# Biases of two projections as extra fp32 matmuls, without GpSimd sums, and new order tables, in a two-layer transformer kernel

## The chip, the cores and the metric

The kernel runs on the eight cores of one Trainium2 chip. Every core runs the same program on two of sixteen sequences, and the cores exchange nothing. The time is the device time of the slowest core, in microseconds (us). A core has five engines: TensorE (PE, with its weight loads as PEld), VectorE (DVE), ScalarE (ACT), GpSimd (POOL) and SyncE (SP), which only issues transfers here.

## The reference

The input x has 16 sequences of 256 tokens and 256 features; 16 heads of 16. Two conditioned blocks follow each other:

```python
# layer 0: four vectors of shift and scale come from time_emb by two small matmuls
h = rmsnorm(x, g1) * (1 + scale1) + shift1
x = x + attention_with_rope(h) @ w_ao + b_ao
h = rmsnorm(x, g2) * (1 + scale2) + shift2
x = x + swiglu(h @ w_fc + b_fc) @ w_fo + b_fo
# layer 1: shifts, scales and gates come from silu(c) @ ada_w.T + ada_b
h = layernorm(x) * (1 + scale1) + shift1
x = x + gate1 * (masked_attention(h) @ proj_w.T + proj_b)
h = layernorm(x) * (1 + scale2) + shift2
x = x + gate2 * (gelu(h @ fc1_w.T + fc1_b) @ fc2_w.T + fc2_b)
```

All arithmetic that the outputs depend on is fp32, apart from the queries and keys, which are split in fp16 parts.

## The kernel before

Everything lives in on-chip memory after the first 50 us. A core's work is cut into *streams*, each for one layer and one sequence: `a` (normalization, qkv, rotation, scores for the softmax maxima), `b` (exponentials, values, heads, output projection, residual), `f` and `g` (feed-forward; `g` is the last one, layer 1, sequence 1), and `c` (conditioning vectors, and matmuls without use that keep TensorE active, called `warm`). A step is written `a01.qkv.2`: stream a, layer 0, sequence 1, kind qkv, number 2. `b00.proj.0` is the output projection of the first 128 tokens of sequence 0 in layer 0.

The order of steps on each engine is written out by hand in four tables, `ORDER["PE"]`, `["DVE"]`, `["ACT"]` and `["Pool"]`. Each engine walks through its table (`steps`), and a step waits on semaphores for what it needs. So an engine's order is fixed, and a step that waits holds up all that stands behind it on its engine. SP loads the inputs in a fixed order, then sends the gates to DRAM and loads them back on all partitions, then writes the four output blocks.

Streams overlap: while `b` of one sequence does its exponentials, `a` of the next computes scores and `f` of the former its matmuls. The steps that join them are these:

- `stats`, `pow`, `rstd`, `norm`: VectorE takes mean and variance of the residual stream, GpSimd raises to the power -1/2 (line 397), VectorE refines the result by one step of iteration (lines 623, 624, 626) and multiplies (lines 634, 636). Then TensorE turns the normalized rows (`turn_x`, line 830), and ScalarE and VectorE apply scale and shift (`h`).
- `heads`, `on`, `on_turn`, `o`, `proj`, `res`: from the values to the projected output and the residual.
- `fc`, `hid`, `fo`, `res`: the feed-forward. `fo` accumulates eight matmuls of 256 columns for each half of the tokens.

Biases of the output projection and the second feed-forward layer enter through `xb`. GpSimd adds the block's input and the bias (in layer 1: gate times bias) into `xb[s]` (line 424), in each of eight uses, and the residual adds the product to it (`residual`, lines 651 and 655). The bias of layer 0 is a row copied to all partitions by the host (`b_row`, 256 KB). For layer 1, VectorE multiplies the gates by the biases (line 590), and the product travels with the gates.

The bias of qkv is added in another way already: a matmul of 64 rows whose stationary operand is one column of `sel`, repeated (`qkv`, in the function `accumulate`, line 839). The fp32 matmuls of the kernel show up in the trace as two records each.

Of the kernel before, what the change touches and what calls it, by code (L numbers as in the profile page):

```python
# [56 lines left out]
def scored(n):  # L57
# [11 lines left out]
        c00.ada.11 a00.score.2 a00.score.3 c00.warm.0 a00.score.4 c00.warm.0 a00.score.5 c00.warm.0
        a00.turn.4 c00.warm.0 c00.warm.0 a00.score.6 b00.st.0 a00.score.7 b00.st.1 a00.score.8 c00.warm.0  # L70
        a00.score.9 b00.st.2 a00.turn.5 b00.st.3 a00.score.10 a00.score.11 b00.st.4 b00.st.5 a00.score.12
        a00.score.13 b00.values.0 a00.turn.6 a00.score.14 b00.st.6 a00.score.15 b00.st.7 b00.st.8 b00.st.9
        a00.turn.7 b00.values.1 b00.st.10 b00.st.11 c00.gates.0 b00.st.12 b00.st.13 b00.values.2 b00.st.14
# [974 lines left out]
```

## Time and profile before

| | us |
|---|---|
| median of 3 runs | 251.62 (251.58 to 251.85) |
| the profiled execution | 250.25 |
| span of its slowest core (core 3) | 248.5 |
| spans of all cores | 245.2 to 248.5 |
| TensorE busy | 220.6 (89%) |
| VectorE busy | 142.7 (57%) |
| ScalarE busy | 105.5 (42%) |
| GpSimd busy | 30.6 (12%) |

The span runs from the first to the last instruction of one core; the time contains also what lies around it, 1.75 us here. TensorE's busy time is modelled by the profiler and includes the `warm` matmuls. "Idle before" is the time that an engine stood still ahead of an instruction, and the name behind it is what ended that. PEclk is the granted clock of TensorE as a share of 2.4 GHz; 0.50 is the lower of its two levels.

### The profile page before, as it was taken

What the parts mean: (1) busy time and instruction counts of PE and PEld (TensorE: products, weight loads), DVE (VectorE), ACT (ScalarE), POOL (GpSimd) and SP (SyncE); (2) the same over time, 40 slices, a digit from 0 to 9 for tenths busy, and PEclk for the clock granted to TensorE, in tenths of its full rate; (3) what the DMA queues carried; (4) which work ended last, traced back from release to release, by engine and by line L of the source; (5) the groups of instructions that cost most, each with busy time, mean ns of one, the idle gap of its engine ahead of it and who ended that gap; (6) DMA issues with size and microseconds to landing.
All of it is one profiled execution on the core that took longest, in us unless ns stands there. A gap on an engine that the chain in (4) does not pass through costs nothing.

```text
span 248.5 us, 3548 instructions; the slowest of 8 cores (245.2 to 248.5 us)
## 1 busy us (share of the span) xinstructions
PE 220.6 (89%) x1348; PEld 140.6 (57%) x1348; DVE 142.7 (57%) x359; ACT 105.5 (42%) x203; POOL 30.6 (12%) x38
## 2 busy tenths in 40 slices
PE   8799999988958999995998999869998979877985
PEld 2593794334636766753646777623455336655863
DVE  5170457793677786506584877670349960786272
ACT  2001241675225375371245343162672685820480
POOL 6050800010630000003030000050000100022000
PEclk9855975699997999999799999995999799999999
DMA  5999997004100000000000000000000000000001
GB/s 71 307 297 315 278 344 218 4 0 119 54 1 0 0 3 0 3 1 0 0 3 0 0 0 3 0 0 0 3 3 0 3 0 3 0 0 21 21 3 42
DMA packets 7314, 13.15 MB, mean 53 GB/s; under 512 B 1272, under 2 KB 4860, under 8 KB 7298
## 3 DMA queue, kind: packets, MB, share of 16 engines
q1 hardware_dynamic: 7298, 12.93, 17.5%
q8 instruction: 11, 0.18, 0.3%
q14 instruction: 5, 0.04, 0.1%
HBM read 12.40 MB, written 0.53 MB: 52 GB/s over the span
## 4 chain that ended last, share of the span: by engine, by line
issue 46%; PE 32%; DVE 8%; ACT 4%; POOL 4%; DMA 3%; SPq 1%; POOLq 0%; ACTq 0%
PE pS L839 8%; DMA rope_s<-in_t 3%; PE pV L927 3%; PE pX L779 3%; DVE neg_max L727 3%; PE pF L803 2%; PE pX L915 2%; PE pF L786 2%; PE pT L839 2%; PE pS L887 2%; PE pX L984 2%; POOL xb L424 1%; PE pF L976 1%; ACT probs L495 1%; PE pS L900 1%
## 5 line engine op out<-in xcount | busy, mean ns | idle before, releaser
L495 ACT ACTIVATE probs<-pX 128x512 f32<-128x512 f32 x64 | 36.4, 598 | 17.7 <-PE pX L915 17.5
L839 PE MATMUL pF<-h_f,w_fc 128*128 128x256 f32 x160 | 39.5, 391 | 0.0
L727 DVE TENSOR_REDUCE neg_max<-pS 128x2 f32<-128x512 f32 x44 | 29.6, 686 | 7.4 <-PE pS L900 5.0
L839 PEld LDWEIGHTS pF<-h_f,w_fc 128*128 128x128 f32 x160 | 28.8, 189 | 7.2 <-issue 3.2
L915 PE MATMUL pX<-qT,kT 64*128 64x256 f16 x128 | 21.7, 289 | 3.6 <-ACT probs L495 2.0
L976 PE MATMUL pF<-w_fo,hidden 128*128 128x256 f32 x96 | 22.7, 386 | 1.7 <-DVE hidden L766 1.7
L976 PEld LDWEIGHTS pF<-w_fo,hidden 128*128 128x128 f32 x96 | 17.5, 190 | 5.5 <-issue 3.3
L397 POOL TENSOR_TENSOR rs_a<-rs_a,minus_half 128x2 f32<-128x2 f32 x5 | 3.9, 777 | 133.3 <-DVE rs_a L616 133.3
L927 PE MATMUL pV<-probs,v_ones 128*32 128x256 f32 x256 | 18.9, 416 | 0.7 <-ACT probs L495 0.7
L839 PE MATMUL pS<-w_qkv,h_a 128*128 128x512 f32 x32 | 18.6, 710 | 0.0
L900 PE MATMUL pS<-kT,qT 64*128 64x256 f16 x88 | 16.3, 298 | 2.4 <-ACT qT L489 1.8
L915 PEld LDWEIGHTS pX<-qT,kT 64*128 64x128 f16 x128 | 6.9, 97 | 17.9 <-ACT probs L495 7.5
L508 ACT ACTIVATE hidden<-pF,half_gate_b 128x256 f32<-128x256 f32 x16 | 7.6, 473 | 20.0 <-PE pF L839 20.0
L727 DVE TENSOR_REDUCE neg_max<-pT 128x2 f32<-128x512 f32 x20 | 13.7, 683 | 2.6 <-PE pS L900 2.5
L786 PE MATMUL pF<-idle 128*128 128x512 f16 x32 | 13.8, 562 | 1.0 <-DVE idle L534 1.0
L489 ACT ACTIVATE qT<-pT 128x512 f16<-128x512 f16 (+1 forms) x12 | 8.9, 745 | 8.4 <-PE pT L887 8.4
L927 PEld LDWEIGHTS pV<-probs,v_ones 128*32 128x32 f32 x256 | 7.0, 115 | 7.9 <-issue 3.7
L435 POOL TENSOR_TENSOR rope_s<-qk,rope 128x256 f32<-128x256 f32 x8 | 8.6, 1099 | 16.9 <-ACT qk L458 16.9
L454 ACT ACTIVATE h_a<-pS,mods 128x256 f32<-128x256 f32 x5 | 2.8, 564 | 18.5 <-PE pS L830 18.5
L839 PEld LDWEIGHTS pS<-w_qkv,h_a 128*128 128x128 f32 x32 | 6.4, 222 | 7.3 <-issue 7.3
L752 DVE SCALAR_TENSOR_TENSOR hidden<-hidden,xs 128x256 f32<-128x256 f32 x16 | 6.8, 423 | 6.2 <-ACT xs L510 6.2
L689 DVE TENSOR_TENSOR rope_c<-qk,rope 128x512 f32<-128x512 f32 x4 | 2.8, 693 | 12.5 <-ACT qk L458 12.5
(153 smaller groups left out, 356.7 us busy)
## 6 DMA issues: line engine op xcount, KB each, us to landing
w_fc<-in_fc SPq DMA_DIRECT2D x6, 512.0 KB, 13.4
w_fo<-in_fo SPq DMA_DIRECT2D x2, 1024.0 KB, 15.9
w_qkv<-in_qkv SPq DMA_DIRECT2D x4, 384.0 KB, 11.6
hidden<-in_ada SPq DMA_DIRECT2D x1, 1536.0 KB, 13.2
gate<-gates_dram SPq DMA_DIRECT2D x2, 512.0 KB, 4.9
probs<-in_t SPq DMA_DIRECT2D x1, 512.0 KB, 6.1
rope_c<-in_t SPq DMA_DIRECT2D x1, 512.0 KB, 7.2
rope_s<-in_t SPq DMA_DIRECT2D x1, 512.0 KB, 8.4
```

Source lines behind the costliest of these rows:

```text
L435: pool.tensor_tensor(dst[:, :, :, e], xp[:, :, :, 1 - e], sin, ALU.mult).then_inc(sem("a_sin"), 1)
L489: act.activation(dst, src, ACT.Copy).then_inc(sem(f"a_keep{n}"), 1)
L495: act.activation(probs[:, n % PRING].rearrange("p k t -> p (k t)"), pX[n % 2][:, :], ACT.Exp, scale=SCALE).then_inc(sem("b_exp"), 1)
L508: act.activation(work[stream][:, n % 2, 0:TOK], fc_bank[stream][n % 2][:, TOK:2 * TOK], ACT.Tanh, scale=0.5, bias=half_gate_b[:, n:n + 1]) ...
L727: dve.tensor_reduce(neg_max[:, t, 2 * p + e:2 * p + e + 3:2], tiles(use_bank(("score", n))[:, :]), AX.X, ALU.max, negate=True).then_inc(se ...
L779: ins = pe.matmul(dst[:, m * SEQS:(m + 1) * SEQS], w[k][:, m * P:(m + 1) * P], vec[:, k], start=(k == 0), stop=(k == KT - 1))
L786: pe.matmul(pF[1][:, :], idle[:], idle[:].unsqueeze(1).to_broadcast([P, 4, P]), start=True, stop=True)
L839: ins = pe.matmul(dst, l, r, start=(n == 0), stop=(n == len(pairs) - 1))
L900: ins = pe.matmul(use_bank(("score", n))[:, i * TOK:(i + 1) * TOK], qT[s][rows, p + i, t * P:(t + 1) * P], kT[s][rows, p + i], start=True, ...
L915: ins = pe.matmul(pX[n % 2][:, k * TOK:(k + 1) * TOK], kT[s][rows, n // 2, k * P:(k + 1) * P], qT[s][rows, n // 2], start=True, stop=True)
L927: ins = pe.matmul(pV[32 * j:32 * j + 32, (n % 2) * TOK:(n % 2 + 1) * TOK], v_ones[s][:, k, h], probs[:, h % PRING, k], start=(k == 0), sto ...
L976: ins = pe.matmul(pF[t][:, 0:D], hid["f"][:, k, t * P:(t + 1) * P], weights["fo", layer][:, k], start=(k == 0), stop=(k == HT - 1))
```

## The change

- `b_row` holds the biases of both layers in partition 0, zero elsewhere. GpSimd clears it first, and SP loads 2 KB for each layer into partition 0.
- `proj` and `fo` start each accumulation with one more fp32 matmul of 256 columns. Its stationary operand is the first column of the identity, repeated 128 times (for `fo`, that column doubled, since the residual halves the product), and its moving operand is `b_row`. There are two such matmuls per `proj` and two per `fo`, and four of each pair.
- All eight `xb` steps and the `xb` buffers are gone. The residual reads the block's input directly; in layer 1 the gate multiplies product and bias together. The gates that travel shrink to half.
- All four order tables are laid out anew. The steps are the same ones except for `xb`.

```diff
     "PE": """
-        c00.warm.0 c00.warm.0 c00.warm.0 c00.warm.0 c00.warm.0 c00.warm.0 c00.warm.0 c00.warm.0 c00.warm.0
-        c00.warm.0 c00.warm.0 c00.warm.0 c00.t1.0 c00.warm.0 c00.warm.0 c00.warm.0 c00.warm.0 c00.t2.0
-        c00.t2.1 a00.turn_x.0 c00.warm.0 c00.warm.0 c00.warm.0 c00.warm.0 a00.qkv.0 a00.qkv.1 c00.ada.0
...
-        a01.turn_x.0 b00.st.15 b00.values.3 a01.qkv.0 b00.heads.0 a01.qkv.1 b00.on_turn.0 b00.on_turn.1
-        a01.qkv.2 b00.proj.0 b00.proj.1 a01.qkv.3 c00.warm.0 c00.warm.0 c00.warm.0 a01.turn.0 c00.warm.0
-        c00.warm.0 f00.turn_x.0 a01.turn.1 a01.turn.2 a01.turn.3 a01.score.0 a01.score.1 f00.fc.0
...
-        b01.st.14 b01.st.15 f00.fo.3 b01.values.3 b01.heads.0 b01.on_turn.0 a10.turn_x.0 b01.on_turn.1
-        b01.proj.0 b01.proj.1 a10.qkv.0 a10.qkv.1 a10.qkv.2 a10.qkv.3 a10.turn.0 f01.turn_x.0 a10.turn.1
...
-        b10.st.3 a10.turn.7 b10.st.4 b10.st.5 b10.values.0 b10.st.6 b10.st.7 a11.turn_x.0 b10.st.8 b10.st.9
...
-        b11.proj.0 b11.proj.1 f10.fo.0 f10.fo.1 g11.turn_x.0 f10.fo.2 f10.fo.3 g11.fc.0 g11.fc.1 g11.fc.2
+        c00.t1.0 c00.warm.0 c00.warm.0 c00.warm.0 c00.warm.0 c00.warm.0 c00.warm.0 c00.warm.0 c00.warm.0
+        c00.warm.0 c00.warm.0 c00.warm.0 c00.warm.0 c00.t2.0 c00.warm.0 a00.turn_x.0 c00.t2.1 a00.qkv.0
+        a00.qkv.1 a00.qkv.2 a00.qkv.3 c00.ada.0 c00.ada.1 c00.ada.2 c00.warm.0 c00.warm.0 c00.warm.0
...
+        a01.turn_x.0 b00.values.3 a01.qkv.0 b00.heads.0 a01.qkv.1 b00.on_turn.0 c00.warm.0 c00.warm.0
+        b00.on_turn.1 b00.proj.0 b00.proj.1 c00.warm.0 c00.warm.0 a01.qkv.2 a01.qkv.3 c00.warm.0 c00.warm.0
+        c00.warm.0 c00.warm.0 f00.turn_x.0 a01.turn.0 f00.fc.0 f00.fc.1 a01.turn.1 a01.turn.2 a01.turn.3
...
+        b01.values.1 a01.score.14 a01.score.15 b01.st.10 b01.st.11 f00.fo.2 a01.turn.7 f00.fo.3 b01.st.12
+        b01.st.13 b01.values.2 b01.st.14 b01.st.15 b01.values.3 a10.turn_x.0 b01.heads.0 a10.qkv.0
+        b01.on_turn.0 b01.on_turn.1 b01.proj.0 b01.proj.1 a10.qkv.1 a10.qkv.2 a10.qkv.3 f01.turn_x.0
...
+        a10.score.14 a10.score.15 b10.st.4 f01.fo.3 b10.st.5 b10.values.0 b10.st.6 b10.st.7 a10.turn.7
+        b10.st.8 b10.st.9 b10.values.1 a11.turn_x.0 b10.st.10 b10.st.11 a11.qkv.0 a11.qkv.1 b10.st.12
...
+        f10.fc.3 b11.on_turn.0 b11.on_turn.1 b11.proj.0 b11.proj.1 f10.fo.0 f10.fo.1 f10.fo.2 g11.turn_x.0
...
     "DVE": """
...
-        f10.hid.0 f10.hid.1 b11.on.0 b11.on.1 f10.arg.2 f10.arg.3 b11.res.0 b11.res.1 f10.hid.2 g11.stats.0
-        f10.hid.3 g11.rstd.0 g11.norm.0 g11.norm.1 g11.h.1 f10.res.0 f10.res.1
-        g11.arg.0 g11.arg.1 g11.hid.0 g11.hid.1 g11.arg.2 g11.arg.3 g11.hid.2 g11.hid.3 g11.res.0 g11.res.1
+        f10.h.1 f10.arg.0 f10.arg.1 f10.hid.0 f10.hid.1 b11.on.0 b11.on.1 f10.arg.2 f10.arg.3 f10.hid.2
+        b11.res.0 f10.hid.3 b11.res.1 g11.stats.0 g11.rstd.0 g11.norm.0 g11.norm.1 g11.h.1 g11.arg.0
+        g11.arg.1 g11.hid.0 g11.hid.1 g11.arg.2 g11.arg.3 g11.hid.2 f10.res.0 g11.hid.3 f10.res.1 g11.res.0
+        g11.res.1
...
     "Pool": """
-        a00.pow.0 c00.bias.0 a00.sin.0 a00.sin.1 b00.xb.0 
-        a01.pow.0 a01.sin.0 a01.sin.1 f00.pow.0 f00.xb.0 a10.pow.0
-        b01.xb.0 f01.pow.0 f01.xb.0 a11.pow.0 b10.xb.0 b11.xb.0 f10.pow.0 g11.pow.0 g11.xb.0
-        f10.xb.0
+        c00.bias.0 a00.pow.0 a00.sin.0 a00.sin.1 a01.pow.0 a01.sin.0 a01.sin.1 f00.pow.0 a10.pow.0 f01.pow.0
+        a11.pow.0 f10.pow.0 g11.pow.0
...
-            sp.wait_ge(sem("bias_cleared"), 1)
+            sp.wait_ge(sem("bias_cleared"), 2)
...
-            load(by_gate[:, 1], a["gate_b"].rearrange("s (l d) -> s l d", l=2), "gate_bias_in")
-            load(b_row[:], a["b_row"], "rows_in")
+            for layer, name in enumerate(("b_row", "gate_b")):
+                load(b_row[0:1, layer].rearrange("p l d -> p (l d)"), a[name][0:1], "rows_in")
...
             pool.memset(bias32[:], 0.0).then_inc(sem("bias_cleared"), 1)
+            pool.memset(b_row[:], 0.0).then_inc(sem("bias_cleared"), 1)
...
+            pool.tensor_tensor(twice[:], id32[:, 0:1], id32[:, 0:1], ALU.add).then_inc(sem("twice_made"), 1)
...
-                    pool.tensor_tensor(xb[s][:], src[:], over_tiles(bias), ALU.add).then_inc(
-                        sem(f"{stream}_xb"), 1)
...
-                    dve.tensor_copy(by_gate[:, 0], tiles(pF[0][0:SEQS, :])).then_inc(sem("gates_made"), 1)
-                    dve.wait_ge(sem("gates_made"), 1)
-                    dve.tensor_tensor(by_gate[:, 1], by_gate[:, 0], by_gate[:, 1], ALU.mult).then_inc(
-                        sem("gates_made"), 1)
+                    dve.tensor_copy(gates[:], pF[0][0:SEQS, :]).then_inc(sem("gates_made"), 1)
...
-                dve.scalar_tensor_tensor(out=dst, in0=total, scalar=scale, in1=xb[s][:, t], op0=ALU.mult,
+                dve.scalar_tensor_tensor(out=dst, in0=total, scalar=scale, in1=x_in, op0=ALU.mult,
...
                     pe.wait_ge(sem("b_o"), TT * job + n + 1)
-                    ins = accumulate(proj_bank[n][:, 0:D],
+                    ins = accumulate(proj_bank[n][:, 0:D], [(id32[:, 0:1].to_broadcast([P, P]), b_row[:, layer, 0])] +
                                      [(o32[:, k, n * P:(n + 1) * P], weights["ao", layer][:, k]) for k in range(KT)])
...
                     pe.wait_ge(sem("f_hid"), fc_base(job) + FC_STEPS[layer] - (n == 0))
+                    if half == 0:
+                        pe.matmul(pF[t][:, 0:D], twice[:].to_broadcast([P, P]), b_row[:, layer, 1], start=True, stop=False)
...
                     pe.wait_ge(sem("g_hid"), n + 1)
                     for t in range(TT):
+                        if n == 0:
+                            pe.matmul(pX[t][:, 0:D], twice[:].to_broadcast([P, P]), b_row[:, layer, 1], start=True, stop=False)
```

## Rows read from the trace of the kernel before

**Rows 1.** The page: TensorE's busy time, and its granted clock in 40 slices

```profile
PE 220.6 (89%) x1348; PEld 140.6 (57%) x1348; DVE 142.7 (57%) x359; ACT 105.5 (42%) x203; POOL 30.6 (12%) x38
...
PEclk9855975699997999999799999995999799999999
```

**Rows 2.** TensorE by window: window, us, busy (records), PEclk, DMA, GB/s

```profile
11.00:24.00 13.00, 12.87 (x45) 0.50 0.99 307
71.00:80.00 9.00, 5.02 (x44) 0.81 0.00 1
80.00:113.00 33.00, 33.00 (x220) 1.00 0.00 1
114.00:124.00 10.00, 7.03 (x30) 0.83 0.00 0
161.00:176.00 15.00, 11.97 (x65) 0.77 0.00 0
219.00:227.00 8.00, 4.61 (x23) 1.00 0.00 0
```

**Rows 3.** Timeline, seam I: start, duration, engine, line, [idle before <- releaser]

```profile
72.08 1.43 DVE L710 TENSOR_TENSOR q_rows<-rope_c,q_rows 128x256 f16<-128x256 f32 x1 [0.82 <-ACT k_rows L480]
73.43 0.41 DVE L710 TENSOR_TENSOR k_rows<-rope_c,k_rows 128x256 f16<-128x256 f32 x1
...
73.90 0.62 PE L887 MATMUL pS<-id,k_rows 128*128 128x128 f16 x8 [2.88 <-DVE k_rows L710]
```

**Rows 4.** Timeline, seam II

```profile
115.72 1.21 DVE L623 TENSOR_TENSOR rs_a<-rs_a 128x2 f32<-128x2 f32 x1 [0.81 <-POOL rs_a L397]
...
118.14 0.44 PE L945 MATMUL pV<-id,oT 128*128 128x128 f32 x2 [2.09 <-DVE oT L744]
```

**Rows 5.** Timeline, seam III

```profile
163.08 1.23 DVE L623 TENSOR_TENSOR rs_a<-rs_a 128x2 f32<-128x2 f32 x1 [0.81 <-POOL rs_a L397]
...
164.34 1.18 DVE L624 SCALAR_TENSOR_TENSOR rs_a<-rs_a 128x2 f32<-128x2 f32 x1
...
166.31 0.78 PE L830 MATMUL pS<-id,xn_a 128*128 128x128 f32 x4 [1.84 <-DVE xn_a L636]
```

**Rows 6.** Timeline, the tail seam and the last matmuls

```profile
222.92 1.22 DVE L623 TENSOR_TENSOR rs_a<-rs_a 128x2 f32<-128x2 f32 x1 [0.58 <-POOL rs_a L397]
...
225.39 0.16 DVE L626 SCALAR_TENSOR_TENSOR rs_a<-rs_a 128x2 f32<-128x2 f32 x1
...
226.15 0.78 PE L830 MATMUL pS<-id,xn_a 128*128 128x128 f32 x4 [1.72 <-DVE xn_a L636]
...
241.70 3.72 PE L984 MATMUL pX<-w_fo,probs 128*128 128x256 f32 x16 [0.57 <-DVE probs L766]
```

**Rows 7.** Groups by line and form: busy us, mean ns, idle before

```profile
L976 PEld LDWEIGHTS pF<-w_fo,hidden 128*128 128x128 f32 x96 | 17.5, 190 | 5.5 <-issue 3.3
...
L424 POOL TENSOR_TENSOR xb<-x,b_row 128x512 f32<-128x512 f32 x4 | 5.1, 1264 | 0.0
...
L590 DVE TENSOR_TENSOR gates<-gates 2x512 f32<-2x512 f32 x1 | 0.7, 681 | 0.0
```

**Rows 8.** The chain that ended last: start, us, what, records

```profile
11.19 6.96 PE pX L779 x32
...
19.37 1.71 PE pF L786 x4
...
226.93 3.46 PE pF L976 x16
```

**Rows 9.** Timeline, the prologue: warm matmuls, t1, and the qkv bias on GpSimd

```profile
0.99 5.30 PE L786 MATMUL pF<-idle 128*128 128x512 f16 x12 [0.99 <-DVE idle L534]
7.94 1.92 PE L779 MATMUL pX<-cond,probs 128*128 128x2 f32 x16 [1.65 <-DMA probs<-in_t]
...
15.13 0.82 POOL L401 CAST bias<-bias 64x768 f16<-64x768 f32 x1
...
16.02 1.63 POOL L403 TENSOR_TENSOR bias<-bias 32x768 f16<-32x768 f32 x1
```

More of the change, by code:

```diff
@@ L69 @@
[L69 to L73, printed above, removed]
@@ L99 @@
+        f10.turn_x.0 b11.st.8 a11.score.15 b11.st.9 b11.values.1 b11.st.10 b11.st.11 a11.turn.7 f10.fc.0
+        b11.st.12 b11.st.13 b11.values.2 b11.st.14 b11.st.15 f10.fc.1 b11.values.3 f10.fc.2 b11.heads.0
+        f10.fc.3 b11.on_turn.0 b11.on_turn.1 b11.proj.0 b11.proj.1 f10.fo.0 f10.fo.1 f10.fo.2 g11.turn_x.0
+        f10.fo.3 g11.fc.0 g11.fc.1 g11.fc.2 g11.fc.3 g11.fo.0 g11.fo.1 g11.fo.2 g11.fo.3
     """,
     "DVE": """
-        c00.silu.0 c00.t1b.0 c00.t1act.0 a00.stats.0 a00.rstd.0 a00.norm.0 c00.mods0.0 a00.norm.1
@@ new lines @@
+        a00.smax.0 a00.smax.1 a00.smax.2 a00.smax.3 a00.slots.0 a00.smax.4 a00.smax.5 a00.smax.6 a00.smax.7
+        a00.slots.1 a00.smax.8 a00.smax.9 a00.smax.10 a00.smax.11 a00.slots.2 a00.smax.12 a00.smax.13
+        a00.smax.14 c00.mods1.0 a00.smax.15 a00.slots.3 a01.stats.0 a01.rstd.0 a01.norm.0 a01.norm.1 a01.h.1
+        a01.cos.0 b00.on.0 c00.gates.0 b00.on.1 a01.cos.1 a01.qkr.0 b00.res.0 b00.res.1 f00.stats.0
+        f00.rstd.0 f00.norm.0 f00.norm.1 a01.rows.0 f00.h.1 a01.qkr.1 a01.rows.1 f00.silu.0 f00.hid.0
@@ new lines @@
+        f00.silu.1 f00.hid.1 a01.keep.1 a01.keep.3 a01.smax.0 a01.smax.1 f00.silu.2 f00.hid.2 a01.smax.2
+        a01.smax.3 f00.silu.3 a01.slots.0 f00.hid.3 a01.smax.4 f00.silu.4 f00.hid.4 a01.smax.5 a01.smax.6
+        a01.smax.7 f00.silu.5 a01.slots.1 f00.hid.5 a01.smax.8 a01.smax.9 f00.silu.6 f00.hid.6 a01.smax.10
+        a01.smax.11 a01.slots.2 f00.silu.7 f00.hid.7 a01.smax.12 a01.smax.13 a01.smax.14 a01.smax.15
+        a01.slots.3 f00.res.0 f00.res.1 a10.stats.0 a10.rstd.0 a10.norm.0 a10.norm.1 a10.h.1 b01.on.0
@@ new lines @@
+        b01.on.1 a10.rows.0 b01.res.0 b01.res.1 f01.stats.0 f01.rstd.0 f01.norm.0 f01.norm.1 a10.rows.1
+        f01.h.1 f01.silu.0 f01.hid.0 f01.silu.1 f01.hid.1 a10.keep.1 a10.keep.3 f01.silu.2 f01.hid.2
+        a10.smax.0 f01.silu.3 f01.hid.3 a10.smax.1 a10.smax.2 f01.silu.4 f01.hid.4 a10.smax.3 f01.silu.5
+        a10.slots.0 f01.hid.5 a10.smax.4 a10.smax.5 f01.silu.6 f01.hid.6 a10.smax.6 a10.smax.7 a10.slots.1
+        a10.smax.8 f01.silu.7 f01.hid.7 a10.smax.9 a10.smax.10 a10.smax.11 a10.slots.2 a10.smax.12
@@ new lines @@
+        a00.keep.4 b00.exp.0 b00.exp.1 b00.exp.2 a00.keep.5 b00.exp.3 b00.exp.4 b00.exp.5 b00.exp.6
+        a00.keep.6 b00.exp.7 b00.exp.8 b00.exp.9 b00.evict.0 b00.exp.10 a00.keep.7 b00.exp.11 b00.exp.12
+        b00.exp.13 b00.exp.14 b00.exp.15 a01.h.0 b00.evict.1 a01.qk.0 b00.o.0 a01.qk.1 b00.o.1 a01.v.0
+        a01.hi.0 f00.h.0 a01.hi.1 a01.keep.0 f00.tanh.0 f00.tanh.1 a01.keep.2 f00.tanh.2 f00.tanh.3
+        f00.tanh.4 a01.keep.4 f00.tanh.5 b01.exp.0 b01.exp.1 f00.tanh.6 b01.exp.2 a01.keep.5 b01.exp.3
@@ new lines @@
+        f00.tanh.7 b01.exp.4 b01.exp.5 b01.exp.6 a01.keep.6 b01.exp.7 b01.exp.8 b01.exp.9 b01.evict.0
+        b01.exp.10 a01.keep.7 b01.exp.11 b01.exp.12 b01.exp.13 b01.exp.14 b01.exp.15 b01.evict.1 a10.h.0
+        b01.o.0 b01.o.1 a10.hi.0 a10.hi.1 a10.v.0 f01.h.0 a10.keep.0 f01.tanh.0 a10.keep.2 f01.tanh.1
+        f01.tanh.2 f01.tanh.3 f01.tanh.4 f01.tanh.5 a10.keep.4 f01.tanh.6 f01.tanh.7 b10.exp.0 b10.exp.1
+        a10.keep.5 b10.exp.2 a10.keep.6 b10.exp.3 b10.exp.4 b10.exp.5 b10.exp.6 b10.exp.7 b10.exp.8
```

146 lines of the change are left out of this document (53 added, 93 removed).

## The prediction

> **What bounds the kernel now.** I read the page first. TensorE is busy for 89% of the span, and the line of its granted clock dips below full speed in several places [rows 1]. The reader should see two things in it: TensorE is the engine with the most work, and yet it has stretches at half speed. The windows then separate two kinds of stage. From 80 to 113 us TensorE is busy in all 33.0 us at full clock [rows 2]: there its own work is all that counts. Between such stages, where one sequence's attention ends and the next normalization starts, it waits. I call these places seams, and the timeline shows four: 71 to 80 us (seam I), 114 to 124 (II), 161 to 176 (III) and 219 to 227 (the tail seam). In their windows TensorE is idle for 9.00 - 5.02 = 3.98, 10.00 - 7.03 = 2.97, 15.00 - 11.97 = 3.03 and 8.00 - 4.61 = 3.39 us, together 13.4 us. At the first three the clock also falls, from 2.4 to 1.2 GHz, after the wait. The mean clocks of 0.81, 0.83 and 0.77 mean 0.19x9 + 0.17x10 + 0.23x15 = 6.9 us of TensorE time lost [rows 2]. So the seams hold 20.3 us.
>
> **What makes the seams long.** In each, a GpSimd sum of input and bias (line 424) starts right behind the power that the normalization needs, and the next VectorE instruction stretches. At seam I the subtraction of line 710 takes 1.43 us where the same form takes 0.41 next, while TensorE waits 2.88 us for it [rows 3]: 1.0 us too much. At II line 623 takes 1.21 us on two elements per partition [rows 4]; line 626, the same size, takes 0.16 at another place [rows 6]: 1.05 too much, in front of a wait of 2.09. At III two sums run back to back, and lines 623 and 624 take 1.23 and 1.18 us [rows 5], 2.1 too much in front of a wait of 1.84. The tail seam again has two sums and line 623 at 1.22, in front of a wait of 1.72 [rows 6]; I take 2.1 too much there as well. TensorE can get back no more than it waited: 1.0 + 1.05 + 1.84 + 1.72 = 5.6 us.
>
> The Trainium skill, page "SBUF — State Buffer", section "Who interferes with whom", says that a VectorE instruction with two SBUF inputs competes with a GpSimd instruction that reads SBUF. By that rule all eight sums, some 10.1 us, could be VectorE time won; counted so, the sum below would be 4.5 us lower. The rows let me count only what TensorE waited for.
>
> **The change, part by part.**
>
> *Removed: eight GpSimd sums*, 1.26 us each [rows 7]. GpSimd is mostly idle, so its own 10.1 us are worth nothing; what they held up is worth 5.6 us. Also worth nothing are one VectorE multiplication for the gates (0.68 us [rows 7], under TensorE work; if that cover were gone, 0.68), half of the gate transfer and most of a 256 KB bias transfer, long before their use.
>
> *Added: sixteen fp32 matmuls*, two per projection and two per second feed-forward layer, four times each. One is two records of 128x256. Sixteen such records take 3.46 us in the chain, so eight matmuls, 0.433 each [rows 8]; sixteen cost 6.9 us. They are issued behind the waits for their data (`b_o`, `f_hid`, `g_hid`), so none of them fills such a wait. Only the last two, in stream g, find cover: TensorE waits 0.57 us there for the third hidden block before its last sixteen records [rows 6]. I charge 6.3 us. Bounds: 6.0 if both are covered; and if a weight load did not lie beside the matmuls, 0.19 more for each of 32 records [rows 7], 13 us. I take the low side, since the 3.46 us of the row nearest to it already contain sixteen such loads.
>
> *Added on GpSimd*: a memset ahead of the identity and one tiny sum. SP now waits for that memset before it loads the qkv bias, with rope, ada, x1 and all later weights queued behind. Eight DMA issues stand before this wait and outlast the memsets, so I take 0; without this cover all of those loads would be late by the memset, under 1 us.
>
> *The order tables.* The steps are the same but for the eight sums, and all warm matmuls stay. What moves:
> - Seam I: b00.proj goes ahead of a01.qkv.2 and .3, four warms follow, and f00's turned rows and first two fc steps go ahead of a01's turns. The statistics of f00 now run under the two qkv steps.
> - Seam II: f00.fo.3 goes ahead of four st and two values steps, so the statistics of a10 have those over them; a10.turn_x goes ahead of b01.heads, and a10.qkv.0 lies between heads and the turns of its result. It has four times the columns of a 256-column matmul, 4x0.433 = 1.7 us, against a wait of 2.09 us that also contained the stretched instruction.
> - Seam III: a11.turn_x goes behind st.9 and values.1, so more work lies over its statistics.
> - Tail: f10.fo.2 goes ahead of g11.turn_x, f10.hid.2 ahead of the residuals. The residuals of f10 move behind g11.hid.2 on VectorE. They delay g11.hid.3 by two instructions, which g11.fo.2 on TensorE covers. Two output transfers behind them on SP come later, but still before the last ones.
>
> Besides the 5.6 us, 13.4 - 5.6 = 7.8 us of idle time and 6.9 us of low clock can be won: 14.7 us. Each seam gets something to do, but VectorE and ScalarE pace III and the tail, and a moved step often only moves the wait. I take half, 7.3 us, with 0 and 14.7 as the ends.
>
> *The prologue.* Now twelve warm matmuls run while t1's weights arrive; they take 5.30 us. t1 then takes 1.92 us for 16 records, 0.12 each [rows 9], and later t2 takes 6.96 us for 32, 0.22 each [rows 8], in a window whose granted clock is 0.50 [rows 2]. The clock line reads 9 in the first slice [rows 1], yet the warms' pitch there, 5.30/12 = 0.44, is the one they have later in the window of clock 0.50, 1.71/4 = 0.43 [rows 8]; so I read the first twelve as run at 1.2 GHz, and t1 behind them at 2.4. In the new table t1 comes first, onto an engine that has done nothing, and the twelve warms follow. So t1 should take 0.22x16 = 3.5 us, 1.6 more, and the warms end near 7.9 + 3.5 + 5.3 = 16.7 us. There t2 may run at 0.12. Further, GpSimd does the qkv bias (0.82 + 1.63 us [rows 9]) before the first power instead of after it, so turn_x may be about 1 us late. Against this, t2.1 now lies behind turn_x, and the first qkv step could start at full clock. I take +1.0 us, between -0.7 and +3.7 (t2 and the first qkv step at the low level).
>
> The Trainium skill, page "TensorE: Matmul & The Clock Gate", section "What's actually happening", says that the array starts throttled and that activity releases it. By that rule moving the warms behind t1 is a loss, and the sum would be up to 2.7 us higher. The trace agrees in the pitch of the first warms.
>
> **The sum**, against the profiled execution's own 250.25 us (a span of 248.5 and 1.75 around it): 250.25 + 6.3 (matmuls) - 5.6 (held by GpSimd) - 7.3 (rest of the seams) + 1.0 (prologue) = 244.65 us. The median of the runs is 251.62, 1.37 above the profiled one, so I expect 246.0 us.
>
> **Rivals.**
> - *Only the GpSimd part comes back* (slower). TensorE is full from 80 to 113 us, the matmuls land there in full, and the new order shifts waits to other places: 250.25 + 6.3 - 5.6 + 1.0 + 1.37 = 253.3 us. It decides as soon as less than 1.7 of the 14.7 us is won. For it: steps that are moved ahead delay others. Against it: more than half of the idle time at the seams has nothing but order behind it.
> - *Everything is won*: 14.7 instead of 7.3, 238.6 us. For it: the low clock follows the waits, so removing one removes the other. Against it: VectorE and ScalarE keep their own work at III and the tail.
> - *Cold prologue*: +3.7 instead of +1.0, 248.7 us. For it: the pitch of the first warms. Against it: t2's weights arrive late anyway.
> - *The change moves nothing*: the attention chain of VectorE and ScalarE sets the pace, hides the matmuls and eats the gains; about 251.6 us. Against it: TensorE's full window [rows 2].
>
> **Chances.** Main case 0.48, everything won 0.15, cold prologue 0.15, nothing moves 0.05, slower rival 0.17. The likeliest case alone spans 243.5 to 249 us. With no more than 0.2 outside, the range is 240.0 to 253.0 us. About 0.2% (0.5 us) is what a measurement of this kernel can tell from no change. Faster by more than that 0.76, within it 0.06, slower 0.18.
>
> **What would show it.** No GpSimd sum, and the VectorE lines of the rstd near 0.16 us at every use. 32 more TensorE records at a pitch of 0.22 us. Idle time at the seams near half of 13.4 us, and a clock that stays up after seams II and III. t1 near 3.5 us, and the first qkv step between 21 and 22.5 us. The prediction is wrong if the full stages lengthen while the seams stay as they are, or if score and exp steps find new waits of several microseconds.

## The result, and the profile after: slower, by a clock level that the prediction did not have

The changed kernel took 255.39 us (median of 4 executions, 255.01 to 256.04) against 251.6 us (251.48 to 251.85) for the kernel before, a ratio of 1.0152 with an interval of 1.0128 to 1.0175. It is slower by 1.5%, and the time lies above the predicted range. In all four executions four or eight cores have a mean granted clock of 0.84 to 0.86, where the free ones have 0.95 to 0.97. The profile shows what lies behind it: from about 80 us on these cores work at a granted clock of 0.81, which no core of the kernel before does in its profile.

The first view of the profiled execution is its cores: span and mean granted clock of each.

```profile
core 0: 229.4 us, clock 0.962
core 1: 230.8 us, clock 0.956
core 2: 251.7 us, clock 0.855
core 3: 251.1 us, clock 0.855
core 4: 228.8 us, clock 0.962
core 5: 231.2 us, clock 0.954
core 6: 253.0 us, clock 0.843
core 7: 253.8 us, clock 0.843
```

The same program runs 22 us apart on cores 2, 3, 6 and 7 and on the other four. Half of the chip finishes at 229 to 231 us, 14 us or more ahead of every core of the kernel before (245.2 to 248.5 us there); the other half needs 251 to 254, and the slowest core is the metric. In the execution of 256.04 us all eight cores had a mean clock of 0.84 to 0.86.

The page of the slowest core answers to [rows 1]:

```profile
PE 233.5 (92%) x1380; PEld 154.3 (61%) x1380; DVE 131.1 (52%) x358; ACT 105.7 (42%) x203; POOL 21.4 (8%) x32
...
PEclk9995798589999888888888888888888888888899
```

TensorE has its 32 new records, GpSimd is down from 30.6 to 21.4 us, and the clock reads 8 from the 14th slice to the 38th. Before, no run of eights stands there. The windows show the level (window, us, busy and records, PEclk, DMA share, GB/s); first core 7:

```profile
84.00:88.00 4.00, 4.00 (x22) 0.81 0.02 4
120.00:124.00 4.00, 4.00 (x16) 0.81 0.00 0
232.00:236.00 4.00, 4.00 (x19) 0.81 0.01 4
236.00:240.00 4.00, 4.00 (x18) 0.88 0.00 0
240.00:244.00 4.00, 3.89 (x18) 1.00 0.00 0
```

and core 0 of the same execution:

```profile
84.00:88.00 4.00, 4.00 (x25) 1.00 0.01 4
120.00:124.00 4.00, 4.00 (x15) 1.00 0.00 0
```

Both are busy for the whole window, so this is no fall after a wait, as those at the seams before [rows 2] are, and 0.81 is neither of the two levels, 1.2 and 2.4 GHz, that the prediction worked with. On core 2 the fall can be dated, and the timelines (start, duration, engine, line, what) show its price in one form of matmul, first core 2 and then core 0:

```profile
78.00:79.00 1.00, 1.00 (x14) 1.00 0.00 0
79.00:80.00 1.00, 1.00 (x18) 0.83 0.00 0
80.00:81.00 1.00, 1.00 (x6) 0.81 0.00 0
```

```profile
74.87 3.69 PE L813 MATMUL pF<-h_f,w_fc 128*128 128x256 f32 x16
...
79.85 2.34 PE L813 MATMUL pF<-h_f,w_fc 128*128 128x256 f32 x8
```

```profile
83.09 1.99 PE L813 MATMUL pF<-h_f,w_fc 128*128 128x256 f32 x8
```

The first feed-forward stage, `f00.fc`, starts at 74.9 us on core 2; the level comes in at 79.1. Eight such records take 2.34 us at 0.81, and 1.95 to 1.99 us at full clock. On core 7 the level comes in at 81.1 and full clock is back at 238.7 us, while its TensorE is still busy. So the level lasts for 158 us, in which 0.19 x 158 = 30 us of TensorE's work is displaced; 22 us of it reach the end. Where the other 8 us go was not tried; waits that shrink are the likely place.

### The profile page after: what moved, and what is told of

It reads as the page before. It is cut to its first block, busy times and chain, and to the rows that moved or that the text cites. A ratio compares the mean times of both kernels' runs of the same rounds, so it can differ in the third digit from the quotient of the medians.

```text
span 253.8 us, 3587 instructions; the slowest of 8 cores (228.8 to 253.8 us)
## 1 busy us (share of the span) xinstructions
PE 233.5 (92%) x1380; PEld 154.3 (61%) x1380; DVE 131.1 (52%) x358; ACT 105.7 (42%) x203; POOL 21.4 (8%) x32
## 4 chain that ended last, share of the span: by engine, by line
PE 81%; ACT 6%; DMA 3%; DVE 3%; issue 2%; SPq 2%; POOL 1%; ACTq 0%; DVEq 0%; POOLq 0%
PE pF L813 17%; PE pS L813 10%; PE pF L956 10%; PE pV L901 8%; PE pX L889 5%; PE pT L813 4%; DMA bias<-in_b_qkv 3%; PE pS L874 3%; PE pS L861 3%; PE pX L966 3%; PE pX L813 3%; PE pV L813 2%; ACT probs L472 2%; SPq L318 2%; PE pX L913 2%
## 5 line engine op out<-in xcount | busy, mean ns | idle before, releaser
L813 PE MATMUL pF<-h_f,w_fc 128*128 128x256 f32 x160 | 45.4, 439 | 0.0
L813 PEld LDWEIGHTS pF<-h_f,w_fc 128*128 128x128 f32 x160 | 33.5, 219 | 7.0 <-issue 1.5
L701 DVE TENSOR_REDUCE neg_max<-pS 128x2 f32<-128x512 f32 x44 | 29.5, 684 | 11.9 <-PE pS L874 8.6
L956 PE MATMUL pF<-w_fo,hidden 128*128 128x256 f32 x96 | 27.5, 440 | 0.0
L956 PEld LDWEIGHTS pF<-w_fo,hidden 128*128 128x128 f32 x96 | 20.9, 222 | 4.0 <-issue 0.5
L901 PE MATMUL pV<-probs,v_ones 128*32 128x256 f32 x256 | 20.3, 442 | 1.7 <-ACT probs L472 1.7
L889 PE MATMUL pX<-qT,kT 64*128 64x256 f16 x128 | 19.6, 307 | 1.8 <-ACT probs L472 1.3
L874 PE MATMUL pS<-kT,qT 64*128 64x256 f16 x88 | 17.5, 310 | 1.0 <-ACT qT L466 0.8
L466 ACT ACTIVATE qT<-pS 128x512 f16<-128x512 f16 x8 | 4.8, 598 | 15.7 <-PE pS L861 15.7
L753 PE MATMUL pX<-cond,probs 128*128 128x2 f32 x16 | 3.5, 353 | 7.9 <-DMA probs<-in_t 7.9
L760 PE MATMUL pF<-idle 128*128 128x512 f16 x32 | 10.7, 451 | 0.0
```

Of the source, the lines that this page charges most:

```text
L466: act.activation(dst, src, ACT.Copy).then_inc(sem(f"a_keep{n}"), 1)
L701: dve.tensor_reduce(neg_max[:, t, 2 * p + e:2 * p + e + 3:2], tiles(use_bank(("score", n))[:, :]), AX.X, ALU.max, negate=True).then_inc(se ...
L760: pe.matmul(pF[1][:, :], idle[:], idle[:].unsqueeze(1).to_broadcast([P, 4, P]), start=True, stop=True)
L813: ins = pe.matmul(dst, l, r, start=(n == 0), stop=(n == len(pairs) - 1))
L874: ins = pe.matmul(use_bank(("score", n))[:, i * TOK:(i + 1) * TOK], qT[s][rows, p + i, t * P:(t + 1) * P], kT[s][rows, p + i], start=True, ...
L889: ins = pe.matmul(pX[n % 2][:, k * TOK:(k + 1) * TOK], kT[s][rows, n // 2, k * P:(k + 1) * P], qT[s][rows, n // 2], start=True, stop=True)
```

## The experiments

**The theories.** One: the change is worth about what the sum said or more, and the level of 0.81 has taken it. Its rival: the change itself is worth nothing, and a part of it (bias matmuls, new order, prologue) costs what the sum put too low. Under the first lies a second question, what brings the level: the added matmuls, the denser order or a part of it, the data, or the chip and the moment. Runs of one set share a chip, and the kernel before was timed beside each set.

**First set (chip 8): the four corners of the change.** Before took 268.33 us here (268.16 to 269.46, 7 executions), 17 us more than on the chip of the comparison.

`old_order_bias_mm`: the changed kernel with the order tables of before, less their sums.

```diff
-        c00.t1.0 c00.warm.0 c00.warm.0 c00.warm.0 c00.warm.0 c00.warm.0 c00.warm.0 c00.warm.0 c00.warm.0
...
+        c00.warm.0 c00.warm.0 c00.warm.0 c00.warm.0 c00.warm.0 c00.warm.0 c00.warm.0 c00.warm.0 c00.warm.0
+        c00.warm.0 c00.warm.0 c00.warm.0 c00.t1.0 c00.warm.0 c00.warm.0 c00.warm.0 c00.warm.0 c00.t2.0
```

> The new arithmetic (sixteen bias matmuls, no GpSimd sums) in the order tables of before, less the xb steps. Theory A (TensorE filled more densely by the new order is granted 0.81 of its clock from about 80 us on): here the seams stay, so no 0.81; the sum of the prediction without its order terms holds, 6.3 - 5.6 = +0.7 us, 250 to 254 us in all. Theory B (the bias matmuls bring the 0.81 about): 0.81 appears on some cores and the time is 265 us or more.

Measured: 244.43, 265.85, 268.32 and 267.36 us. The 244.43 has all cores at a mean clock of 0.936 to 0.950; each of the others has one pair of cores at 0.82 to 0.83.

`new_order_no_bias`: the changed kernel without its sixteen bias matmuls. It leaves the biases of proj and fo out.

```diff
-                    ins = accumulate(proj_bank[n][:, 0:D], [(id32[:, 0:1].to_broadcast([P, P]), b_row[:, layer, 0])] +
+                    ins = accumulate(proj_bank[n][:, 0:D],
...
-                    if half == 0:
-                        pe.matmul(pF[t][:, 0:D], twice[:].to_broadcast([P, P]), b_row[:, layer, 1], start=True, stop=False)
```

> The changed kernel without its sixteen bias matmuls; the biases of the two projections are left out of the computation. Theory A: the 0.81 stays, since the order is what fills TensorE, and the time falls by the matmuls alone at that clock, 6.9/0.81 = 8 us or less, to 247 to 250 us; cores without the 0.81 near 223 us. Theory B: no core is granted 0.81, and the time is 223 to 228 us.

Measured: 230.5 us (229.99 to 230.96), no core at 0.81 in any of four executions.

`old_order_no_bias`: both edits; it leaves the same biases out.

> The order of before without GpSimd sums and without bias matmuls; the biases of the two projections are left out of the computation. It prices the GpSimd sums alone. The prediction's price: 5.6 us less than before, 246 us. If their removal also keeps the clock from falling to 0.5 behind seams II and III: up to 5 us more, 241 us. If it is worth nothing: 251.6 us. No core at 0.81.

Measured: 262.27, 258.99, 262.33 and 239.59 us. In the profiled 262.27 cores 0, 1, 4 and 5 have a mean clock of 0.82 to 0.83 and spans of 257 to 261 us, the other four 0.93 to 0.94 and 236 to 238 us.

`new_order_xb`: the kernel before with the new tables of TensorE, VectorE and ScalarE; GpSimd keeps its eight sums.

> The arithmetic of before (GpSimd sums, no bias matmuls) with the new tables of PE, DVE and ACT, and the GpSimd table of before. Theory A: some cores are granted 0.81 and reach 248 to 252 us, others lie near 225 to 230 us. Theory B (bias matmuls): no 0.81, and all cores lie at 225 to 232 us. If the GpSimd sums held up as much as predicted also in this order, the cores without 0.81 are about 5 us above those of the changed kernel less its 6.9 us of matmuls, 227 us.

Measured: 239.7 us (237.56 to 241.05), no core at 0.81 in four executions.

What follows: the rival falls. Without the level each part helps or costs as the sum has it by sign. On the level both theories of these expectations missed: it is no mark of the bias matmuls, and none of the denser order either. Here it came with the old order, in three of four executions with them and in three of four without, and not once in eight with the new order.

The 244.43 us show one thing more, as its trace has the old order, no sums and no level. Windows of core 7 around seams II and III, against 0.83 and 0.77 in [rows 2]:

```profile
108.00:124.00 16.00, 14.09 (x91) 1.00 0.00 1
152.00:172.00 20.00, 18.72 (x119) 1.00 0.00 1
```

So the low clock behind seams II and III goes with the sums alone, before any step is moved; only that of seam I stays (0.81 from 71 to 80 us, as before).

**Second set (chip 15; before 268.68 us, 266.79 to 269.75).** The changed kernel itself, and three with a part less: no proj matmuls, no fo matmuls, and no warm matmuls between `b00.on_turn.0` and `f00.turn_x.0`. The first two leave out those biases.

```diff
-        a01.turn_x.0 b00.values.3 a01.qkv.0 b00.heads.0 a01.qkv.1 b00.on_turn.0 c00.warm.0 c00.warm.0
-        b00.on_turn.1 b00.proj.0 b00.proj.1 c00.warm.0 c00.warm.0 a01.qkv.2 a01.qkv.3 c00.warm.0 c00.warm.0
-        c00.warm.0 c00.warm.0 f00.turn_x.0 a01.turn.0 f00.fc.0 f00.fc.1 a01.turn.1 a01.turn.2 a01.turn.3
+        a01.turn_x.0 b00.values.3 a01.qkv.0 b00.heads.0 a01.qkv.1 b00.on_turn.0
+        b00.on_turn.1 b00.proj.0 b00.proj.1 a01.qkv.2 a01.qkv.3
+        f00.turn_x.0 a01.turn.0 f00.fc.0 f00.fc.1 a01.turn.1 a01.turn.2 a01.turn.3
```

> The changed kernel as it is, beside the kernel before on the same chip. Three kernels near it (old order with bias matmuls, new order without them, new order with GpSimd sums) had executions without the 0.81 clock at 244, 230 and 240 us. Theory A (0.81 comes with the level of TensorE's load on several cores at once): most executions here have it, and take 253 to 257 us; one without it would take 231 to 234 us. Theory C (the 0.81 is a property of chip and moment): it appears in this kernel exactly when it appears in the kernel before.

> The changed kernel without the bias matmuls of proj; the bias of the two attention outputs is left out of the computation. Only these lie before 80 us, where the clock went to 0.81. If they bring it about, it is gone and the time is 229 to 231 us; if load in general does, it stays, at 249 to 253 us.

> The changed kernel without the bias matmuls of fo; the bias of the two feed-forward outputs is left out of the computation. Everything up to 96 us is the changed kernel. If what happens before 80 us brings the 0.81 about, it is here as in the changed kernel, and the time is 250 to 253 us; without it 229 to 231 us.

> The changed kernel without the eight warm matmuls of the first seam (65 to 73 us), so TensorE has 1.7 us less to do just ahead of the fall to 0.81. Theory A: if that lowers the load enough, no 0.81, and the time is 231 to 235 us; the clock may then fall to 0.50 for 3 us at 75 us and cost up to 2 us. If not, 253 to 257 us as before.

Measured: 234.2 us (233.2 to 234.67) for the changed kernel, 232.02 with fo matmuls only, 231.82 with proj matmuls only, 234.35 without the warms. No core had 0.81 in any of these sixteen executions, so the set cannot say what brings the level. It says what the matmuls cost without it: eight for proj 234.2 - 232.02 = 2.2 us, eight for fo 2.4. The warms at seam I are worth nothing measurable, though they do keep the clock up: without them it falls to 0.50 between 74 and 81 us on five of the eight profiled cores (a mean of 0.84 from 71 to 80 us on core 3), and the time stays the same.

This profile is the one to read the seams in. Windows of core 3 (after the window: PE, PEld, DVE, ACT and POOL busy, PEclk, DMA share, GB/s), against [rows 2]:

```profile
71.00:80.00 9.00, 8.06 (x47) 5.79 (x47) 5.29 (x22) 4.99 (x10) 0.69 (x1) 1.00 0.02 8
80.00:108.00 28.00, 28.00 (x210) 20.25 (x207) 19.11 (x42) 15.62 (x32) 0.00 (x0) 1.00 0.01 1
108.00:121.00 13.00, 11.58 (x78) 6.55 (x78) 7.21 (x26) 5.04 (x10) 0.69 (x1) 1.00 0.00 0
150.00:163.00 13.00, 12.13 (x87) 6.30 (x86) 6.61 (x23) 7.97 (x15) 0.69 (x1) 1.00 0.01 1
199.00:214.00 15.00, 14.25 (x70) 12.13 (x69) 7.32 (x21) 4.76 (x11) 0.69 (x1) 1.00 0.01 1
```

Between seam III and the tail, TensorE alone (window, busy, PEclk, DMA share, GB/s), first this kernel and then the kernel before:

```profile
163.00:199.00 36.00, 34.02 (x297) 1.00 0.01 1
176.00:219.00 43.00, 38.07 (x307) 0.96 0.01 2
```

The four seams hold 0.94 + 1.42 + 0.87 + 0.75 = 4.0 us of idle time (13.4 before) and no low clock (6.9 before). The stretch between III and the tail, to which the prediction gave nothing, holds 2.0 us of idle time where before it held 4.9 and 0.04 x 43 = 1.7 us of low clock. The timeline at seam II shows a part of the reason, against [rows 4], and the groups by form (busy, mean ns, idle before) show the new matmuls:

```profile
110.00 0.69 POOL L393 TENSOR_TENSOR rs_a<-rs_a,minus_half 128x2 f32<-128x2 f32 x1 [36.97 <-DVE rs_a L589]
110.72 0.16 DVE L596 TENSOR_TENSOR rs_a<-rs_a 128x2 f32<-128x2 f32 x1 [0.80 <-POOL rs_a L393]
110.91 0.16 DVE L597 SCALAR_TENSOR_TENSOR rs_a<-rs_a 128x2 f32<-128x2 f32 x1
```

```profile
L954 PE MATMUL pF<-b_row,twice 128*128 128x256 f32 x12 | 4.1, 420 | 0.0
...
L813 PE MATMUL pX<-b_row,id 128*128 128x256 f32 x8 | 2.7, 423 | 1.0 <-ACT oT L479 1.0
L813 PE MATMUL pV<-b_row,id 128*128 128x256 f32 x8 | 2.4, 379 | 0.0
L964 PE MATMUL pX<-b_row,twice 128*128 128x256 f32 x4 | 1.3, 405 | 0.1
```

The rstd instruction that took 1.21 us takes 0.16 at all eight uses (150 to 161 ns). The 32 records are as long as other matmuls of their size (387 ns for `w_fc`), and one group waits for the data of its step, as foreseen.

**Third set (chip 6; before 268.25 us, 266.89 to 269.4, 19 executions).** Which stretch of the order decides? The kernel before against itself, the changed kernel, and two crossings cut in all tables behind `b00.values.3`: old order up to there and new behind, and the reverse. Both crossings do the biases by matmul, without sums. As the cut falls where the two tables have placed different numbers of warms, the first crossing has three warm matmuls more than the changed kernel and the second three fewer.

> The kernel before, unchanged, with a profile and the clock of every core. On two chips it took 268 to 269 us, against 251.6 us on the one of the prediction. Theory A (TensorE at 0.81 of its clock on some or all cores): its profile shows 0.81 from the full stage at 80 us on, on the cores that are slow, and other cores, if any, at 245 to 249 us. If the 268 us have another cause, the clock is 0.91 to 0.93 on all cores.

> The changed kernel on the same chip as the other three. Without the 0.81 clock 233 to 235 us, as in its four executions on another chip; with it 253 to 257 us. If the chip decides alone, it does as the kernel before does here.

> The changed kernel's arithmetic; the tables of before up to the last values step of b00 (57 to 60 us), the new ones from there. It prices the new prologue. The prediction has the new prologue 1.0 us slower (-0.7 to +3.7), so this one is at 229 to 235 us. If the order of the later part decides on the 0.81, it behaves as the changed kernel does.

> The changed kernel's arithmetic; the new tables up to the last values step of b00, those of before from there. Without 0.81 near 244 us plus or minus the prologue's share of 1 us. If the order of the later part decides on the 0.81, it shows it in most executions, as the old order with bias matmuls did (three of four, 266 to 268 us); if the prologue does, it shows it as rarely as the changed kernel.

Measured: before against itself 267.9 us, ratio 0.9986 (0.9939 to 1.0033). The changed kernel 234.36 (233.17 to 234.53), no 0.81. Old prologue and new rest 253.57, 232.17, 231.46, 251.93 and 231.57, two of five with 0.81. New prologue and old rest 268.6 to 271.22 in eleven of twelve executions, with one to three pairs of cores at 0.81, and 247.54 in the twelfth, without it. Two views of before on this chip, its cores and the windows of core 7:

```profile
core 0: 246.4 us, clock 0.917
...
core 7: 267.2 us, clock 0.804
```

```profile
84.00:88.00 4.00, 4.00 (x18) 0.96 0.00 0
88.00:92.00 4.00, 4.00 (x26) 0.81 0.01 4
```

So before has the same split, 246 against 267 us, and its level comes in later, as its fc stage does. By the cores, `f00.fc` starts at 77.3 to 81.5 us here and the level at 85.7 to 87.3; in the first profile of the changed kernel these are 74.4 to 77.6 and 79.1 to 81.3. What stands behind `b00.values.3` matters more than what stands ahead of it, but the prologue is not without effect: the changed kernel and the old prologue with the same rest differ in how often the level comes (none of four, two of five), too few to be sure.

**Fourth set (chip 15; before 267.56 us, 267.1 to 268.67).** The cut is moved behind seam II (`b01.values.3`); one kernel of before with zeros as the moving operand of the layer-0 fc matmuls (one half written by ScalarE, as shown, the other by VectorE in the same way), to see whether the data draw the level (it leaves that layer's feed-forward out); and the changed kernel with its prologue mended.

```diff
-                    act.activation(h[stream][:, 0], turned[stream][0][:, 0:TOK], ACT.Identity,
-                                   bias=m[:, 2:3], scale=m[:, 0:1]).then_inc(sem(f"{stream}_h0"), 1)
+                    if stream == "f" and layer == 0:
+                        act.activation(h[stream][:, 0], turned[stream][0][:, 0:TOK], ACT.Copy,
+                                       scale=0.0).then_inc(sem(f"{stream}_h0"), 1)
```

```diff
-        c00.t1.0 c00.warm.0 c00.warm.0 c00.warm.0 c00.warm.0 c00.warm.0 c00.warm.0 c00.warm.0 c00.warm.0
-        c00.warm.0 c00.warm.0 c00.warm.0 c00.warm.0 c00.t2.0 c00.warm.0 a00.turn_x.0 c00.t2.1 a00.qkv.0
+        c00.warm.0 c00.warm.0 c00.warm.0 c00.warm.0 c00.warm.0 c00.warm.0 c00.warm.0 c00.warm.0
+        c00.warm.0 c00.warm.0 c00.warm.0 c00.warm.0 c00.t1.0 c00.t2.0 c00.warm.0 a00.turn_x.0 c00.t2.1 a00.qkv.0
...
-        c00.bias.0 a00.pow.0 a00.sin.0 a00.sin.1 a01.pow.0 a01.sin.0 a01.sin.1 f00.pow.0 a10.pow.0 f01.pow.0
+        a00.pow.0 c00.bias.0 a00.sin.0 a00.sin.1 a01.pow.0 a01.sin.0 a01.sin.1 f00.pow.0 a10.pow.0 f01.pow.0
```

> The changed kernel's arithmetic, the tables of before up to the last values step of b01 (114 us), the new ones from there. Theory D (the fall is decided once, where TensorE enters the first full stage, at 78 to 86 us): as with the old order, most executions have the 0.81, 260 to 266 us; one without it 238 to 242 us. Theory E (the load of any full stage can decide it): as often as in the changed kernel, rarely here, 238 to 242 us.

> The changed kernel's arithmetic, the new tables up to the last values step of b01, those of before from there. Theory D: as rarely at 0.81 as the changed kernel, 236 to 241 us. Theory E: in most executions at 0.81, above 255 us.

> The kernel before, with zeros instead of the normalized rows as moving operand of fc in layer 0 (the first feed-forward of both sequences sees zeros: this part of the computation is left out). Instructions and their times are the same. If the level follows the current that TensorE draws, the 0.81 is gone or comes later than 86 us, and the time is 251 to 252 us where the kernel before takes 268. If it follows how busy TensorE is, it takes 268 us like the kernel before.

> The changed kernel with two moves in the prologue: the twelve warm matmuls ahead of t1 again, and the first power ahead of the qkv bias on GpSimd. turn_x of a00 should come at 18.5 instead of 20.6 us and the first qkv step at 21 to 22.5 instead of 24.8. If nothing later waits for something else, 2 to 3.5 us less than the changed kernel's 234.3: 231 to 232.5 us.

Measured: old order to seam II 261.33 us (260.58 to 262.51), four of four with 0.81. New order to seam II 245.05 (244.67 to 245.41), none of four. Zeros: 250.93, 267.34, 270.85 and 272.45, so three of four with 0.81 all the same; one of four without it, against none of seven of the kernel before beside it, is too few to tell. Prologue mended: 231.31 (230.86 to 233.37), none of four.

In this set, then, the order ahead of seam II decides whether the level comes, and it is the old order that draws it. That fits the windows: in the five profiles that have the level, it comes in between 79 and 88 us. Zeros in one operand of the stage where it falls do not keep it away for certain.

The same five profiles (the first one, the old order without biases, before on the third chip, new prologue with old rest, old order to seam II) date its end. On all 22 cores that have it, it lasts 157.5 to 160.5 us (short stretches at 0.50 inside it included), and just as long on both cores of a pair. The other cores' end does not set this: in the first profile the level ends 6 to 10 us after them, in that of before about when they do. There the free cores end at 245.5 to 246.9 us, and core 2 is back at full clock at 245.5 (each core's time runs from its own first instruction):

```profile
240.00:244.00 4.00, 3.06 (x14) 0.81 0.00 0
244.00:248.00 4.00, 4.00 (x20) 0.93 0.09 33
```

The chain of the changed kernel (core 5 of this chip's profile without the level) and of the mended one show the prologue's part: start, us, what, records.

```profile
6.05 10.05 DMA bias<-in_b_qkv
17.05 1.64 POOL bias L399
20.59 1.09 PE pS L804 x4
21.68 3.21 PE pX L753 x16
24.89 7.22 PE pS L813 x10
```

```profile
7.48 2.39 PE pX L753 x16
11.49 3.54 PE pX L753 x16
16.65 3.20 PE pX L753 x16
19.85 7.31 PE pS L813 x10
```

In the changed kernel the transposes of `turn_x` (L804) wait for the power of a00, which stands on GpSimd behind the qkv bias, and that behind a transfer that lands at 16.1 us. In the mended kernel this is gone, t1 takes 2.39 us behind the warms, and the first qkv step starts 5.0 us earlier, of which 2.9 us reach the end by this set and the second. The third set says the same of the old prologue (231.6 against 234.4 us, executions without the level).

**Fifth set (chip 6 again, later; before 251.31 us, 250.5 to 254.64, 11 executions, no core's mean clock under 0.887).** The changed kernel and the mended one, to see them where before is undisturbed.

> The changed kernel once more, in six executions. Without the 0.81 clock 233 to 235 us; with it 253 to 257 us. On a chip where the kernel before takes 251.6 us (no 0.81) the changed one is expected at 255 us, as in the comparison; where the kernel before takes 268 us, at 234.

> The changed kernel with the warm matmuls ahead of t1 and the first power ahead of the qkv bias, in six executions beside it. 3 us less than the changed kernel where neither has the 0.81: 231 to 232 us. Its later tables are those of the changed kernel, so where that one has the 0.81 this one has it too, at 250 to 254 us.

Measured: the changed kernel 234.49 us as the median of seven, five between 232.54 and 234.92 and two, 256.14 and 260.63, with the level on one and two pairs of cores. The mended kernel 233.21, 233.19 and 232.12 without the level and 252.66 to 255.78 with it in five of eight, so a median of 253.5. Against before, executions without the level alone: changed 0.9295 (0.9249 to 0.9342), mended 0.9254 (0.919 to 0.9319). These intervals overlap, and the medians behind them are 233.4 and 233.2 us: here, side by side, the mending is worth 0.2 us. Two expectations missed: the changed kernel was not at 255 us where before was free, and the mended one did not have the level when the changed one had it, but more often.

The same chip had held the kernel before at 267 to 269 us in 29 of 29 executions (19 beside the third set and its ten against itself), and now at 251 in 11 of 11. So there is something about the chip or the hour that no kernel here sets, and the order acts differently with it. In the four experiment sets where before had the level, the kernels with the new order up to seam II never had it (0 of 36 executions), and those with the old one almost always (63 of 66); the two crossings of the third set, cut ahead of it, had it in 2 of 5 and 11 of 12. In the comparison and in the fifth set, where before was free of it (0 of 4 and 0 of 11), only the kernels with the new order had it (4 of 4, 2 of 7, 5 of 8). Neither order is safe from it, and what it follows is not shown.

The Trainium skill, page "TensorE: Matmul & The Clock Gate", section "Seeing it yourself", describes a peak-current limiter that takes a whole die to 13/16 of the clock once a third core on it runs dense matmuls, holds it while the load lasts, and does not trip on zeros. The value agrees with the 0.81 of every window above. The rest agrees in part only. The cores fell in pairs (0 and 1, 2 and 3, 4 and 5, 6 and 7), never one core of a pair alone; by the cores' mean clocks one pair alone had the level in some executions of six kernels (before; old order with matmuls; old order without biases; new prologue and old rest; changed; mended), and two to four pairs in others. All eight cores were dense in executions without it. It ended after 158 to 160 us with its own TensorE still at work, and zeros in one stage's moving operand left it in three of four.

## Why the prediction was wrong

**The step that failed.** The sum took every dense stage at the durations of [rows 7, 8], with the clock either at 2.4 GHz or, after a wait, at 1.2. It argued "TensorE is full from 80 to 113 us", and in a full stage saw no way for time to be lost but its own work. The runs show a third level for just that case: 0.81, on a busy engine, from about 80 us on and for 158 to 160 us. It had no term and no rival; its price is 255.4 - 234.2 = 21 us (22 between cores of one execution), and 268.3 - 251.6 = 17 us for the kernel before. The forecast of faster holds where the level stays away (234.2 to 234.5 us, on two chips), but the number fails there too: 17 us won instead of 5.6, below the range's lower end of 240.0 and below the rival in which everything is won (238.6).

**The terms, at full clock.** Measured differences are of medians, and those with a star rest on one execution without the level.

| term | predicted, us | measured, us | from |
|---|---|---|---|
| GpSimd sums removed | -5.6 | -9.2; -12.0* | sums in new order 239.7 to 230.5; old order 251.6 to 239.6 (two chips) |
| sixteen matmuls | +6.3 | +3.7; +4.6; +4.8* | 230.5 to 234.2 (two chips); second set, 2.2 + 2.4; old order 239.6 to 244.4 |
| order and prologue | -7.3 + 1.0 | -9.1*; -10.2*; -11.9 | without biases; with matmuls; with sums (the last two: two chips) |
| of it the prologue | +1.0 | +2.9; +2.8; +0.2 | mended or old against new, three sets |
| level 0.81 | 0 | +21 | 234.2 to 255.4 |

- *The sums.* Mechanism right, size too small. I counted the stretch of VectorE instructions only where TensorE waited behind one, and priced the low clock that follows such a wait with the order. The trace of the old order without sums shows full clock at seams II and III, so 1.7 + 3.5 = 5.2 of the 6.9 us of low clock belong to the sums: 5.6 + 5.2 = 10.8 us, between the 9.2 and 12.0 measured. The 9.2 are rather too low, as the kernel with sums in the new order keeps the first power ahead of the qkv bias: its first qkv step starts at 19.2 to 22.7 us on cores 0, 3, 5 and 7, against 23.2 to 23.8 without sums. The Trainium skill, page "SBUF — State Buffer", section "Who interferes with whom", has the two engines compete for a port, and the trace agrees (1.21 us beside a sum, 0.16 without); by that rule I reckoned 10.1 us for all eight sums, and the measurement lies nearer to it than to my 5.6.
- *The matmuls.* Sized too high: 0.23 to 0.30 us each reach the end, not 0.433. The records have the expected length (379 to 423 ns, overlapping), so part of them presumably takes the place of later waits. Which ones was not tried.
- *The order.* "I take half" of 14.7 us was too careful: 16.3 of the 20.3 us at the seams are gone, the idle time down to 4.0 us and the low clock to nothing. Another 3 us or so of idle time and 1.7 of low clock went between seam III and the tail, where I had looked for nothing. These figures are those of order and sums together. That VectorE and ScalarE would pace seam III and the tail was wrong, with 0.87 and 0.75 us of idle time left there.
- *The prologue.* t1 took 3.54 us on core 0 (predicted 3.5), the first qkv step started at 24.9 us instead of 21 to 22.5. I had `turn_x` one microsecond late; it was held longer, because the qkv bias, which now stands ahead of the power on GpSimd, waits for its transfer. All three measured values, +0.2 to +2.9 us, lie within my bounds of -0.7 and +3.7; why the fifth set has so little of it is open.
- *The slower rival* named the right sign with the wrong mechanism: the waits at the seams did not merely shift, they went.

**What stays open.** Why the old order up to seam II draws the level in some sets and the new one in others, what differs between chips or hours, and why the comparison on record found it in four of four executions of the changed kernel and in none of before. Over all chips the changed kernel's order and matmuls as they stand showed it in 4 of 4, 0 of 4, 0 of 4 and 2 of 7 executions, the kernel before in 0 of 4, in all 50 executions of the first four sets, on three chips, with times of 267 to 270 us, and in 0 of 11 on one of these later. Some executions of which no trace was kept do not fit a level of one length either: one pair at a mean clock of 0.88 and 251 us in the kernel with zeros, one at 0.82 and 257 to 259 us in the changed kernel (260.63). No run split the fc stage itself, and no run varied how many cores work.

## What to carry to other kernels

A sum of durations from one execution holds the clock of that execution. Where TensorE is full on all eight cores, read the span and granted clock of each core first, and reckon the time once at full clock and once at 0.81: here the two lie 17 to 22 us apart, as much as or more than all that the change did. Judge an edit by executions, or by cores of one execution, at the same clock, on more than one chip; and where a helper on GpSimd overlaps with VectorE, take it out of the stretch ahead of a seam before counting its own time.

Which version to keep is not settled by these runs. Without the level the changed kernel beats the one before by 17 us, and with its prologue mended it is at 231.3 us against 234.2 on one chip. But in the one set where both ran side by side they were at 233.2 and 233.4 us without the level, and the mended one had the level in five of eight executions against two of seven, so that its median was 253.5 us against 234.5. With the level either takes 253 to 261 us, so in a bad hour it is no faster than before in a good one.

## What the runs showed of the hardware that I had not expected

- A granted clock of 0.81 on a fully busy TensorE, coming in between 79 and 88 us, 4 to 10 us after the core's first feed-forward matmul. In the profiles without it at that point, it did not come at later dense stages either.
- On all 22 cores of the five profiles that show it, it lasted 157.5 to 160.5 us, whatever the kernel and whenever the other cores ended, with TensorE still at work when it went.
- It takes whole pairs of cores, one to four pairs in many combinations, and can differ from one execution to the next of one kernel on one chip.
- For one kernel and one chip it was there in 29 of 29 executions and later in 0 of 11.
- Eight GpSimd instructions of 1.26 us, on an engine busy for 12% of the span, cost 9 to 12 us at the end.
